# Gathering the rows of a graph network tile by tile instead of slot by slot

### What is the reference?

```python
# attention layer, three times; E = 200000 edges
xl = (x @ W + b).reshape(-1, 2, 64)
s = leaky_relu(xl[dst] + xl[src], 0.2)
logits = einsum('ehf,hf->eh', s, a)
ex = exp(logits - segment_max(logits, dst)[dst])
alpha = ex / segment_sum(ex, dst)[dst]
out = elu(segment_sum(xl[src] * alpha[:, :, None], dst) + (x @ Wr)[:, None, :]).mean(axis=1)

# relation layer
m = (feat @ weight[etype])[src]          # one of 16 products for each edge
out = segment_sum(m, dst)
```

### What was edited?

GpSimd gathers each tile once, in the order in which the tiles lie in memory: 391 groups of four, 1564 gathers a pass, from one list of indices that stays in SBUF. Three new tables of the preparation say for each slot where in the ring its tile lies (`at`), how many groups of tiles must have landed (`need`), and, for each group of tiles, how many steps must be done before its place is free (`done`). In the attention layers four transfers a step on the sync engine's queue copy the slots' tiles from the ring (`tiles`) to a buffer of four groups (`xs`) for TensorE, while VectorE reads the ring itself, with one operation a slot. GpSimd counts up `landed` two groups after it has issued a group. In the relation layer TensorE reads the ring at an address from the table. The loops over the gathers are unrolled. The index loads of the passes are gone, and the preparation gathers only the targets of a slot's edges, not their codes.

```diff
+TILE_GROUPS = -(-TILES // GROUP)
+RING = 16
+SPARE = TILE_GROUPS % RING
...
+def count_of(eng, e, name, at, top):
+    return eng.value_load(e[name][0:1, bass.ds(at, 1)], min_val=1, max_val=top)
+
+
+def table_values(nc, e, engine, name, first, count, top):
+
+    _, values = nc.values_load_multi_w_load_instructions(
+        e[name][0:1, bass.ds(first, count)], engines=[engine], min_val=0, max_val=top,
+        skip_runtime_bounds_check_because="tables of the preamble, bounded by the counts of slots, tiles and places")
+    return values
...
-            nc.vector.tensor_scalar(runi[:, :], run[:, :], float(ROWS - 1), None, ALU.min).then_inc(run_ready, 1)
+            nc.vector.tensor_scalar(runi[:, :], run[:, :], float(TILE_GROUPS * GROUP - 1), None, ALU.min).then_inc(run_ready, 1)
+            nc.vector.tensor_scalar(run[:, :], run[:, :], float(TILE_GROUPS * GROUP - 1), None, ALU.min).then_inc(tabs_ready, 1)
...
-            dve.wait_ge(gathered, 16 * 2 * J)
-            nc.vector.tensor_copy(node[:, :, :], rows[:, 0, :, :]).then_inc(chain, 1)
-            nc.vector.tensor_copy(code[:, :, :], rows[:, 1, :, :]).then_inc(chain, 1)
+            nc.vector.tensor_scalar(reach[:, :], k["slot_id"][:, 0:4], float(GROUP), float(GROUP), ALU.mult, ALU.add).then_inc(tabs_ready, 1)
...
+            nc.vector.tensor_tensor(held[:, :, :], reach[:, :].unsqueeze(2).to_broadcast([P, 4, N]),
+                                    first_block[:, 0:N].unsqueeze(1).to_broadcast([P, 4, N]), ALU.subtract).then_inc(tabs_ready, 1)
+            dve.wait_ge(tabs_ready, 3)
+            nc.vector.scalar_tensor_tensor(out=held[:, :, :], in0=held[:, :, :], scalar=0.0, in1=runs[:, :].unsqueeze(1).to_broadcast([P, 4, N]),
+                                           op0=ALU.max, op1=ALU.min).then_inc(tabs_ready, 1)
+            dve.wait_ge(tabs_ready, 4)
+            nc.vector.tensor_reduce(count[:, :], held[:, :, :], AX_X, ALU.add).then_inc(tabs_ready, 1)
+            dve.wait_ge(w_turned, 3)
+            nc.vector.tensor_copy(run_row[:, :], ps_f[0][0:J, 0:P]).then_inc(tabs_ready, 1)
+            nc.vector.tensor_scalar(done_i[:, :], ps_f[0][0:4, P:2 * P], float(GROUP - 1), None, ALU.add).then_inc(tabs_ready, 1)
+            dve.wait_ge(tabs_ready, 7)
+            nc.vector.tensor_scalar(at_row[:, :], run_row[:, :], RING * GROUP - 1, None, ALU.bitwise_and).then_inc(tabs_ready, 1)
+            nc.vector.tensor_scalar(need_row[:, :], run_row[:, :], 2, None, ALU.logical_shift_right).then_inc(tabs_ready, 1)
+            nc.vector.tensor_scalar(done_i[:, :], done_i[:, :], 2, None, ALU.logical_shift_right).then_inc(tabs_ready, 1)
+            dve.wait_ge(tabs_ready, 10)
+            nc.vector.tensor_scalar(need_row[:, :], need_row[:, :], 1, None, ALU.add).then_inc(tabs_ready, 1)
...
+            pe.wait_ge(tabs_ready, 5)
+            nc.tensor.transpose(ps_f[0][0:J, 0:P], run[:, :], k["ident"][:, :]).then_inc(w_turned, 1)
+            nc.tensor.transpose(ps_f[0][0:4, P:2 * P], count[:, :], k["ident"][:, :]).then_inc(w_turned, 1)
...
-        xs, hot = ring[:, 0, :, :], ring[:, 1, :, :]
-        idx = sb("idx", [P, RING * GROUP], I32)
+        tiles, hot = ring[:, 0, :, :], ring[:, 1, :, :]
+        xs = sb("xs", [P, 4, GROUP, P])
...
                 def load_windows(n, i, fresh):
 
                     q = i % 4
-                    ws = windows(mybir.EngineType.SP, n * (RING * GROUP) + i * GROUP, GROUP)
+                    at = n * (RING * GROUP) + i * GROUP
+                    ws = windows(mybir.EngineType.SP, at, GROUP)
+                    last = count_of(sp, e, "need", at + (GROUP - 1), TILE_GROUPS)
+                    ats = places(mybir.EngineType.SP, at, GROUP)
                     if not fresh:
                         sp.wait_ge(z_ready, l * STEPS + n * RING + (i - 3))
                         sp.sem_inc(k["begun"], 1)
                     for s in range(GROUP):
-                        sp.dma_start(xlw[:, q * GROUP + s, :], table[bass.ds(ws[s] * P, P), :]).then_inc(xlw_loaded[q], 16)
+                        sp.dma_start(xlw[:, q * GROUP + s, :], table[bass.ds(ws[s] * P, P), :]).then_inc(loaded[q], 16)
+                    sp.wait_ge(landed, l * TILE_GROUPS + last)
+                    sp.sem_inc(k["begun"], 1)
+                    for s in range(GROUP):
+                        sp.dma_start(xs[:, q, s, :], tiles[:, bass.ds(ats[s], 1), :].rearrange("p a f -> p (a f)")).then_inc(loaded[q], 16)
...
-                def load_index(n, i, fresh):
-
-                    q = i // 4 % 4
-                    if not fresh:
-                        for r in range(4):
-                            sp.wait_ge(gathered[q * 4 + r], l * (BODIES * 64) + (n * 64 + i // RING * 64))
-                        sp.sem_inc(k["begun"], 1)
-                    sp.dma_start(idx[:, q * BATCH:q * BATCH + BATCH],
-                                 d["srcs"][:, bass.ds(n * (RING * GROUP) + i * GROUP, BATCH)]).then_inc(idx_loaded[q], 16)
...
                 def loads(n, i):
-                    if i % 4 == 0 and stage(n, i, -8):
-                        load_index(n, i + 8, isinstance(n, int) and n == 0 and i < 8)
                     load_windows(n, i, isinstance(n, int) and n == 0 and i < 4)
...
-                def gather(n, i, fresh):
-
-                    if not fresh:
-                        pool.wait_ge(msg_ready, l * STEPS + n * RING + (i - (RING - 1)))
-                    if i % 4 == 0:
-                        pool.wait_ge(idx_loaded[i // 4], l * (BODIES * 16) + n * 16 + 16)
-                    pool.sem_inc(k["begun"], 1)
+                pool.sem_inc(k["begun"], 1)
+
+                def land(q):
+
+                    pool.wait_ge(gathered[q % RING], l * per_layer(q % RING) + (q // RING * 64 + 64))
+                    pool.sem_inc(landed, 1)
+
+                for q in range(TILE_GROUPS):
+                    if q >= 2:
+                        land(q - 2)
+                    if q >= RING:
+                        free = count_of(pool, e, "done", q - RING, STEPS)
+                        pool.wait_ge(msg_ready, l * STEPS + free)
+                        pool.sem_inc(k["begun"], 1)
                     for s in range(GROUP):
                         nc.gpsimd.indirect_dma_start(
-                            xs[:, i * GROUP + s, :], None, table,
-                            bass.IndirectOffsetOnAxis(ap=idx[:, i * GROUP + s:i * GROUP + s + 1], axis=0)).then_inc(gathered[i], 16)
-
-                for i in range(RING):
-                    gather(0, i, True)
-                with pool.Fori(1, BODIES) as n:
-                    for i in range(RING):
-                        gather(n, i, False)
+                            tiles[:, q % RING * GROUP + s, :], None, table,
+                            bass.IndirectOffsetOnAxis(ap=index[:, q * GROUP + s:q * GROUP + s + 1], axis=0)).then_inc(gathered[q % RING], 16)
+                land(TILE_GROUPS - 2)
+                land(TILE_GROUPS - 1)
...
                         pe.wait_ge(hotT_ready, g + 1)
-                        pe.wait_ge(xlw_loaded[i % 4], l * (STEPS * 16) + n * (RING * 16) + (i // 4 * 64 + 64))
-                        pe.wait_ge(gathered[i], l * (BODIES * 64) + n * 64 + 64)
+                        pe.wait_ge(loaded[i % 4], l * (STEPS * 32) + n * (RING * 32) + (i // 4 * 128 + 128))
...
                         for s in range(GROUP):
-                            nc.tensor.matmul(z[:, s * P:s * P + P], xs[:, i * GROUP + s, :], k["ident"][:, :], start=(s == 0), stop=False,
+                            nc.tensor.matmul(z[:, s * P:s * P + P], xs[:, i % 4, s, :], k["ident"][:, :], start=(s == 0), stop=False,
                                              is_transpose=True, **ONE)
...
+                        ats = places(mybir.EngineType.DVE, n * (RING * GROUP) + (i - MESSAGE) * GROUP, GROUP)
...
-                        nc.vector.tensor_tensor(msg[:, j % 2, :, :, 0:D], xs[:, j * GROUP:j * GROUP + GROUP, :].rearrange("p s (h f) -> p s h f", h=HEADS),
-                                                p.unsqueeze(3).to_broadcast([P, GROUP, HEADS, D]), ALU.mult).then_inc(msg_ready, 1)
+                        for s in range(GROUP):
+                            last = nc.vector.tensor_tensor(msg[:, j % 2, s, :, 0:D], tiles[:, bass.ds(ats[s], 1), :].rearrange("p a (h f) -> p (a h) f", h=HEADS),
+                                                           p[:, s, :].unsqueeze(2).to_broadcast([P, HEADS, D]), ALU.mult)
+                        last.then_inc(msg_ready, 1)
...
+            sp.dma_start(index[:, :], d["codes"]).then_inc(weights_loaded, 16)
...
+            for q in range(TILE_GROUPS):
+                if q >= 2:
+                    land(q - 2)
+                if q >= RING:
+                    free = count_of(pool, e, "done", q - RING, STEPS)
+                    pool.wait_ge(s_ready, free)
+                    pool.sem_inc(k["begun"], 1)
...
+                at = n * (RING * GROUP) + i * GROUP
```

(122 more changed lines are left out.)

46 lines of the change are left out of this document (19 added, 27 removed).

### Where does the old version spend its time?

One profiled execution on the slowest core, in us unless ns is written; L12 is line 12 of the kernel. 1 busy time (PEld: TensorE's weight loads), 2 busy tenths in 40 slices (PEclk: granted clock), 3 DMA queues, 4 the chain that ended last, 5 costly groups with the idle time before them and its releaser, 6 DMA issues. The chain is left out here.

```text
span 9480.1 us, 193758 instructions
## 1 busy us (share of the span) xinstructions
PE 6424.4 (68%) x46812; PEld 5367.2 (57%) x46812; DVE 5515.5 (58%) x15761; ACT 2030.6 (21%) x5161; POOL 6339.9 (67%) x6694
## 2 busy tenths in 40 slices
PE   4788888877577888888768788888864333333332
PEld 1676677766266677667627666666752333333332
DVE  2577777777367777777637777777765333333333
ACT  1222222222222222222222222222223000000000
POOL 1677777777077777777617777777740777777775
PEclk5899999999599999999959999999987555555555
DMA  2344444444144444444314444444426111111111
GB/s 82 103 108 109 108 108 108 108 109 100 30 111 108 108 108 108 108 109 108 84 48 109 109 108 108 108 108 108 108 68 234 27 27 27 27 27 27 27 27 33
DMA packets 1121370, 825.76 MB, mean 87 GB/s; under 512 B 302403, under 2 KB 1001077, under 8 KB 1120822
## 3 DMA queue, kind: packets, MB, share of 16 engines
q0 software_dynamic: 213920, 383.94, 17.8%
q1 hardware_dynamic: 891138, 432.10, 15.9%
q10 hardware_dynamic: 15764, 4.80, 0.2%
HBM read 740.04 MB, written 79.97 MB: 86 GB/s over the span
## 5 line engine op out<-in xcount | busy, mean ns | idle before, releaser
L804 POOL DMA_INDIRECT ring<-table,idx x4992 | 4738.3, 949 | 2153.7 <-issue 1514.2
L1438 POOL DMA_INDIRECT rows<-rel_table,idx_r x1664 | 1573.8, 946 | 651.2 <-issue 507.1
L1097 DVE TENSOR_TENSOR acc<-acc,bank 128x130 f32 x4992 | 1412.5, 283 | 581.2 <-issue 200.4
L1524 PE MATMUL bank<-rows,hot_r 128*128 128x64 f32 x3328 | 815.9, 427 | 1277.8 <-DMA rows<-rel_table,idx_r 1146.1
L869 PE MATMUL bank<-ident,ring 128*128 128x128 f32 x4992 | 797.0, 283 | 1224.7 <-DMA ring<-table,idx 1190.4
L1101 DVE TENSOR_TENSOR zl<-bank,zl 128x512 f32<-128x512 f32 x1248 | 861.0, 690 | 1284.7 <-ACT zl L1024 1280.0
L1524 PEld LDWEIGHTS bank<-rows,hot_r 128*128 128x128 f32 x3328 | 740.8, 328 | 1353.5 <-issue 1202.9
L902 PE MATMUL bank<-msg,ring 128*128 128x130 f32 x9984 | 1450.5, 286 | 58.2 <-DVE acc L1097 55.3
L1024 ACT ACTIVATE zl<-bank 128x512 f32<-128x512 f32 x1248 | 745.3, 597 | 3142.7 <-PE bank L872 3038.5
L885 PE MATMUL bank<-zl,slide 128*32 128x128 f32 x9984 | 1366.4, 281 | 0.0
L872 PE MATMUL bank<-hotT,xlw 128*128 128x128 f32 x9984 | 1360.3, 281 | 0.0
(11 more groups left out here) (191 smaller groups left out, 3922.9 us busy)
## 6 DMA issues: line engine op xcount, KB each, us to landing
xlw<-table SPq DMA_DIRECT2D x4992, 64.0 KB
ring<-table,idx POOLq DMA_INDIRECT x4992
rel_table<-prod SPq DMA_DIRECT2D x98, 512.0 KB, 3.3
rows<-rel_table,idx_r POOLq DMA_INDIRECT x1664
table<-xl SPq DMA_DIRECT2D x147, 128.0 KB, 1.8
mask_in<-masks SPq DMA_DIRECT2D x624, 24.1 KB
idx<-srcs SPq DMA_DIRECT2D x312, 8.0 KB
link_in<-chains SPq DMA_DIRECT2D x312, 0.5 KB
```

The lines of the kernel that those rows point to most:

```text
L804: nc.gpsimd.indirect_dma_start(xs[:, i * GROUP + s, :], None, table, bass.IndirectOffsetOnAxis(ap=idx[:, i * GROUP + s:i * GROUP + s + 1], ...
L1097: nc.vector.tensor_tensor(a, a, ps_s[s // 2][:, s % 2, :, :].rearrange("p h f -> p (h f)"), ALU.add).then_inc(acc_done, 1)
L1438: nc.gpsimd.indirect_dma_start(rows[:, slot, :], None, rel_table, bass.IndirectOffsetOnAxis(ap=idx[:, slot:slot + 1], axis=0)).then_inc(ga ...
L1524: nc.tensor.matmul(ps_s[i % 4][:, s, :], hot[:, i, s, :], rows[:, slot, :], start=True, stop=True).then_inc(s_ready, 1)
```

### What were the times without the change?

| | before |
| --- | --- |
| time, median of three | 9470.64 us |
| the profiled execution | 9481.96 us, span 9480.1 us |
| TensorE matmul busy | 6424.4 us (68%) |
| VectorE busy | 5515.5 us (58%) |
| ScalarE busy | 2030.6 us (21%) |
| GpSimd busy | 6339.9 us (67%) |
| indirect gathers, attention layers | 4992, 949 ns of GpSimd each |
| indirect gathers, relation layer | 1664, 946 ns each |

### What happened to the run time?

Run time went up by 32.5%.

| | before | after |
| --- | --- | --- |
| time, median | 9470.35 us (9468.74 to 9471.99) | 12552.24 us (12544.87 to 12553.83) |
| ratio, 95% interval | | 1.3253 (1.323 to 1.3276) |
| the profiled execution's span | 9480.1 us | 12543.0 us |
| table reads and transfers issued by the sync engine, a step | 1 read; 4 transfers, masks and indices | 3 reads; 8 transfers, masks |

A forecast was written before the change was run, and what follows sets the result against it. The prediction took GpSimd's issue of gathers to bound the kernel, with the sync engine probably pacing the changed attention layers. From 9471 us it took 120, 200 and 15 and added 80: about 9220 us, range 8950 to 9650.

The forecast's parts named there:

- VectorE's four message operations: Attention layers: four operations instead of one of 0.67 us, perhaps 0.4 us a step more, which VectorE can take.
- the term for the sync engine: Attention layers: its queue needs 4.5 to 5.0 us a step, probably sets the pace near 4.85, giving back about 200 us.
- The issues: Sync engine, attention layers: eight transfers a step instead of four, each 0.33 us and 0.05 us register work, 3.0 us.
- The copies: Sync engine, attention layers: tile copies, among the eight transfers a step, each priced at 0.33 us plus 0.05 us register work.
- The table reads: Sync engine, attention layers: three a step instead of one, 0.30 us each, 0.9 us together.
- the margin for waits and branches: Sync engine, attention layers: an estimate raising 4.3 us a step, mask loads included, to 4.5 to 5.0 us.
- The rival that the prediction gave for a slower kernel: Attention layers: sync engine, also waiting for landings between issues, needs 5.4 us a step; about 9850 us; slower given 0.22.
- The relation layer: Relation pass: fewer gathers give about 120 us less, since TensorE and VectorE have room.
- GpSimd's added table read: GpSimd, once per group: it should hide behind the running gather.
- The preparation: Preparation: thirteen gathers fewer give some 15 us less.
- What the gathers are worth: Four passes: 100 of 1664 gathers fewer in each, 1.25 us apiece, 125 us a pass, 500 us if nothing else limits.
- start-up, jitter and late landings: Whole kernel: 80 us added for start-up, jitter and landing seen two groups late.

### Why was the prediction wrong?

The prediction gave 9220 us, in a range of 8950 to 9650, and 12552.24 us were measured. The direction was wrong as well.

**The main cause.** In the attention layers the sync engine's own instruction stream sets the pace at 7.58 us a step (a step is one group of four slots), where GpSimd's gathers had set it at 5.02 us. For each step it issues eight transfers and reads three tables, one after another, and its trace shows no wait for a semaphore in the stretch of 200 us. 1248 steps at 2.56 us more are some 3190 us. Three runs show it. With the same bytes copied by one transfer a step instead of four, and one table read less, the kernel took 9732.93 us. With one issue more for the same bytes it took 13327.6 us, 0.62 us more a step. With the copies and the sync engine's two added table reads left out, and the changed gathers, the late counting of landings and VectorE's four message operations kept, it took 8971.53 us.

**The step that failed is the term for the sync engine: 4.5 to 5.0 us a step by the prediction, 7.58 measured.** The prediction named the sync engine as the one that would set the pace, and had its size wrong, in four places that add up and one check that it left out:

- The issues were counted as 0.33 us plus 0.05 us of register work. From one row load to the next 0.53 us pass, since there is a further register instruction (0.03 us), and a pause of 0.03 to 0.05 us between any two. For the four row loads that is 2.1 to 2.2 us instead of 1.5.
- The copies were priced like the row loads. An issue of a copy, from SBUF to SBUF, takes 0.51 us instead of 0.33, and with its register work 0.64. Four take 2.5 us instead of 1.5. It is not the bytes: with an eighth of them the issue took 0.51 us as well, and the time was 12533.23 us.
- The table reads were counted as 0.30 us each, the median of a stretch in which three of four followed a row load. Right behind a copy a read still took 0.30 to 0.33 us, but the two that follow another table read took 0.45 and 0.46. With register operations, a check and pauses around them the three take 2.2 us from the last copy to the next row load, instead of 0.9.
- Pauses longer than 0.1 us were not counted at all apart from the margin for waits and branches: 2.5 us at the end of each loop of 16 steps and about five of 0.37 to 0.39 us in between, together some 0.3 us a step.
- The check: what the sum of medians leaves out was known from the kernel before, and wasn't used. There the sync engine waited 68 of 200 us for TensorE, so it was at work or in pauses for up to 132, 3.3 us a step, with one table read and about five transfers. The prediction's own prices give about 2.2 us for that. A sum that misses a third of what is there misses it after the change too.

**The rival that the prediction gave for a slower kernel** named the right engine, and priced it at 5.4 us a step and 9850 us. It put the excess down to the sync engine's waits between its issues until gathered tiles have landed. No such wait is in the stretch of the trace, and the run that kept this wait but issued one copy took 5.33 us a step. What fills the time are the instructions themselves, and the copies' bytes do not matter.

**The relation layer: right.** The prediction gave 120 us less there; the gathers' stretch went from 2081 to 1952 us, 129 less. The gathers there run one per 1.25 us as before, and 100 fewer are made. GpSimd's added table read before each group costs nothing in that pace, as predicted.

**The preparation: right in direction, small in size.** The prediction gave 15 us less; the first gather of the attention layers starts 27 us earlier.

**VectorE's four message operations: right.** The prediction gave 0.4 us a step more for them, off the path. They take 282 ns each, 1.13 us a step instead of 0.67. With one operation from a fixed place again the kernel took 12529.21 us, so they are not on the path. Even at 4.72 us a step, with the copies left out, VectorE was busy 162 of 200 us and GpSimd set the pace.

**What the gathers are worth: right.** The prediction gave 500 us if nothing else became the limit. With the copies left out the kernel was 501 us faster than before. That is 14 us short of the 515 for gathers and preparation together; the 80 us that the prediction set against them for start-up, jitter and late landings were not there.

TensorE's slower matmuls are a consequence. It was busy 129 of 200 us instead of 164, its mean granted clock was 0.82 instead of 0.97 of 2.4 GHz, a mean over its two levels of 1.2 and 2.4 GHz, and its matmuls from the copied rows took 340 ns instead of 284. With the copies left out it was busy 174 us, the clock was 1.00, and the matmuls took 280 ns.

### What carries over to other kernels?

An engine that only issues transfers is not in the table of busy shares, but it is an engine: price its stream from start to start of neighbouring instructions, not by their durations, and test the price on the kernel before, where period minus waits must come out. Work moved to "a queue" is paid on the stream that issues it, per instruction and hardly per byte: an issue of 64 KB took 509 ns and one of 256 KB, from a fixed place, 471. Where a change removes work from the engine that sets the pace, the next engine's room is the whole budget: here 1.7 us a step (5.0 less 3.3), for an addition of over 4 us (7.58 less 3.3).

The Trainium skill says, in DMA: Bandwidth & Descriptors, section Issuing engines are not separate DMA queues, that starting transfers from several engines saves only the sequencer's time, which is usually small beside the transfer. Here the sequencer's time is not small: the four copies and two added table reads, with what stands around them, filled it and made the kernel a third slower. Whether some of the copies would fit on another engine's queue was not tried.

### What was not expected of the hardware?

- An issue with a source in SBUF at a place held in a register took 509 ns, one with a source in memory 333 ns. The length of the rows made no difference (64, 256 or 512 bytes a row: 509, 504, 509 ns); 2048 bytes a row, from a fixed place, took 471 ns. What part of it is the kind of source and what the register was not separated.
- The read of four table values took 0.30 us behind a row load, 0.30 to 0.33 us right behind a copy of 64 KB, 0.46 us behind another table read, 0.47 us behind the load of one row of `chains`, and 0.88 us in the median of a stretch where three of four followed one transfer of 256 KB.
- At the end of a loop of 16 steps the sync engine's full stream stood still for 2.5 us, with one copy a step as with four. In the kernel before, and with the copies left out, where the stream had slack, it was 0.23 us. The cause was not tested.
- GpSimd's table read of 0.29 us before each group of gathers did not lengthen the pace of its gathers: 161 in 200 us with and without it.
- A table read whose values nothing uses is not in the program that runs; an experiment that adds work must be counted in the trace before its time is read.
